# Edge logits in a three-layer graph transformer: products by VectorE in the accumulation banks, sums by ScalarE

## The diff under test

VectorE multiplies in place: two operations per tile, each over two chunks (2 x 129 columns of one bank). ScalarE then reads each chunk from the bank with a scaled copy that also sums it into logit_c. The next tile's products and the softmax wait for ScalarE's new semaphore a_l where they waited for a_v. GpSimd's gathers still wait for a_v. ScalarE's new step stands behind its node steps and in front of the activation that writes hT. The wait for hr_in counts 16 for every load of a slot; the old expression counted 5 for each step of one tile.

```diff
@@ layer_end
-            done = [... for k in range(4)] + [(a_v, NT * (l + 1)), (soft_dve, 6 * NG * (l + 1))]
+            done = [... for k in range(4)] + [(a_l, NT * (l + 1)), (soft_dve, 6 * NG * (l + 1))]
@@ TensorE, softmax transpose
-                        pe.wait_ge(a_v, count(b0, GROUP_FIRST[g + 1] - 1))
+                        pe.wait_ge(a_l, count(b0, GROUP_FIRST[g + 1] - 1))
@@ TensorE, logit products
-                            pe.wait_ge(a_v, count(b0, t - 1))
+                            pe.wait_ge(a_l, count(b0, t - 1))
@@ TensorE, aggregation
-                        pe.wait_ge(hr_in[t % 3], slot_count(in_slot(3, t % 3, l), t, t % 3, 3))
+                        pe.wait_ge(hr_in[t % 3], in_slot(3, t % 3, l) + 16 * (t // 3 + 1))
@@ ScalarE, between the node steps and the activation that writes hT
+                    if on(2):
+                        t = i - 2
+                        act.wait_ge(a_v, count(b0, t))
+                        for j in range(J):
+                            op = nc.scalar.activation(junk[:, j, :], bank[3 + j // 2][:, (j % 2) * (D + 1):(j % 2 + 1) * (D + 1)],
+                                                      ACT.Copy, scale=float(D) ** -0.5, accum_out=logit_c[:, t * J + j:t * J + j + 1])
+                        op.then_inc(a_l, 1)
@@ VectorE
-                        if t:
-                            dve.wait_ge(a_v, count(b0, t - 1))
-                        for j in range(J):
-                            op = nc.vector.tensor_tensor_reduce(
-                                out=junk[:, j, :], in0=bank[3 + j // 2][:, (j % 2) * (D + 1):(j % 2 + 1) * (D + 1)],
-                                in1=er[:, k4, j, :], scale=float(D) ** -0.5, scalar=0.0, op0=ALU.mult, op1=ALU.add,
-                                accum_out=logit_c[:, t * J + j:t * J + j + 1])
+                        for n in range(2):
+                            ps = bank[3 + n][:, 0:2 * (D + 1)].rearrange("p (j f) -> p j f", j=2)
+                            op = nc.vector.tensor_tensor(ps, ps, er[:, k4, 2 * n:2 * n + 2, :], ALU.mult)
                         op.then_inc(a_v, 1)
```

More of the change, by code:

```diff
@@ L612, in gnn_program @@
         ah_out = [sem(f"ah_out{k}") for k in range(4)]
-        a_e, a_v = sem("A_pe"), sem("A_dve")
+        a_e, a_v, a_l = sem("A_pe"), sem("A_dve"), sem("A_act")
         b_e, b_v = ([sem(f"B_{w}{n}") for n in range(m)] for w, m in (("pe", 3), ("dve", 3)))
@@ L649, in layer_end @@
         def layer_end(l):
-            done = [(ah_out[k], in_slot(4, k, l + 1)) for k in range(4)] + [(a_v, NT * (l + 1)), (soft_dve, 6 * NG * (l + 1))]
+            done = [(ah_out[k], in_slot(4, k, l + 1)) for k in range(4)] + [(a_l, NT * (l + 1)), (soft_dve, 6 * NG * (l + 1))]
             if l == LAYERS - 1:
```

## What the kernel has to compute

```python
logits = jnp.sum(q[dst] * k[src], axis=-1) * (1.0 / jnp.sqrt(d))
m = segment_max(logits, dst)
e = jnp.exp(logits - m[dst])
z = segment_sum(e, dst)
alpha = e / jnp.maximum(z[dst], 1e-16)
agg = segment_sum(alpha[:, None] * v[src], dst)
h = agg + skip          # relu between layers
```

## Baseline

| | us |
|---|---|
| median of 3 runs (2819.07 to 2823.8) | 2822.13 |
| the profiled execution: its time | 2822.06 |
| its span in the trace | 2820.1 |
| TensorE matmuls busy | 2244.6 (80%) |
| TensorE weight loads busy | 1754.3 (62%) |
| VectorE busy | 1996.6 (71%) |
| ScalarE busy | 1439.2 (51%) |
| GpSimd busy | 1506.1 (53%) |
| line 1658, 588 reductions, busy | 134.9 |

### Its profile

How to read it: one execution, slowest core, us unless ns; L and a number is a source line. 1 busy time by engine, 2 the same in 40 slices (tenths; PEclk the granted TensorE clock), 3 DMA queues, 4 the chain that set the end, 5 groups by cost and what they waited for, 6 DMA issues and landing times. The chain is left out here.

```text
span 2820.1 us, 55290 instructions
## 1 busy us (share of the span) xinstructions
PE 2244.6 (80%) x14133; PEld 1754.3 (62%) x14133; DVE 1996.6 (71%) x9954; ACT 1439.2 (51%) x3039; POOL 1506.1 (53%) x1577
## 2 busy tenths in 40 slices
PE   0699999999888888866888777688877988847763
PEld 0577777777777777755656555565555766647663
DVE  3466676679778888765676765677776988758774
ACT  0377777788566666652333343233334765603332
POOL 1777777702777777417554204644501544545776
PEclk9999999999999999987899898899989988859886
DMA  6367766655455555455666444665643544445552
GB/s 77 94 164 181 178 173 181 176 161 150 127 140 145 145 146 145 113 77 151 167 180 173 143 126 118 170 172 166 180 130 103 165 137 132 136 112 170 172 159 82
DMA packets 633576, 410.19 MB, mean 145 GB/s; under 512 B 155896, under 2 KB 563551, under 8 KB 633371
## 3 DMA queue, kind: packets, MB, share of 16 engines
q1 hardware_dynamic: 573397, 330.57, 42.9%
q0 software_dynamic: 50176, 75.81, 11.3%
q10 hardware_dynamic: 9798, 1.42, 0.6%
HBM read 213.77 MB, written 195.34 MB: 145 GB/s over the span
## 5 line engine op out<-in xcount | busy, mean ns | idle before, releaser
L990 POOL DMA_INDIRECT er<-u,gi x588 | 557.3, 948 | 779.7 <-DMA gi<-srcslot_d 356.4
L446 ACT ACTIVATE ob<-zb,fbias,ri 128x128 f32<-128x128 f32 x784 | 320.7, 481 | 14.9 <-DMA out_rows<-ob 14.2
L700 DVE SCALAR_TENSOR_TENSOR g1T<-bseg,g1T,bank 128x128 f32<-128x128 uint8 x567 | 195.3, 345 | 122.5 <-PE bank L1210 111.9
L972 POOL DMA_INDIRECT er<-in_x,gi x196 | 185.3, 945 | 168.8 <-DMA gm<-in_xsrc_idx 104.3
L412 ACT ACTIVATE xT<-bank 128x512 f32<-128x512 f32 x196 | 117.0, 597 | 286.7 <-PE bank L350 279.9
L952 POOL DMA_INDIRECT er<-in_x,gi x196 | 189.1, 965 | 122.9 <-DMA slotv<-in_slot_ids 60.9
L1003 POOL DMA_INDIRECT out_rows<-e,gi x196 | 191.2, 976 | 111.7 <-issue 103.5
L499 DVE TENSOR_TENSOR zb<-bank,x 128x512 f32<-128x512 f32 x196 | 133.9, 683 | 148.6 <-PE bank L362 70.4
L684 DVE TENSOR_SCALAR sel<-bseg,ordcol,alpha_c 128x128 f32<-128x128 uint8 x588 | 179.5, 356 | 72.5 <-DMA bseg<-seg_d 71.6
L362 PEld LDWEIGHTS bank<-ws_s,h2T 128*128 128x128 f32 x1568 | 221.7, 204 | 10.3
L955 POOL DMA_INDIRECT map_d<-slotv,gm x196 | 194.0, 990 | 59.7 <-issue 53.9
(11 more groups left out here) (237 smaller groups left out, 5353.9 us busy)
## 6 DMA issues: line engine op xcount, KB each, us to landing
xr<-in_x SPq DMA_DIRECT2D x196, 256.0 KB
u<-e SPq DMA_DIRECT2D x196, 256.0 KB, 2.8
out_rows<-ob SPq DMA_DIRECT2D x196, 256.0 KB
hs_d<-er SPq DMA_DIRECT2D x147, 256.0 KB, 2.6
u<-r SPq DMA_DIRECT2D x98, 256.0 KB
hr<-hs_d SPq DMA_DIRECT2D x98, 256.0 KB, 3.2
bseg<-seg_d SPq DMA_DIRECT2D x147, 128.0 KB
msg_d<-mrow SPq DMA_DIRECT2D x49, 256.0 KB
```

The costliest lines, as they stand in the source:

```text
L446: op = nc.scalar.activation(ob[:, k, j, :], zb[:, u % 4, j, :], ACT.Identity, scale=ri[:, u % 4, 0, j:j + 1], bias=fbias[:, u % 4, j:j + 1])
L700: nc.vector.scalar_tensor_tensor(g1T[:, k, j * P:(j + 1) * P], segs[:, j, 1, :], before, ps[:, j * P:(j + 1) * P], ALU.mult, ALU.add).then ...
L990: gp.indirect_dma_start(er[:, k, j, 0:D], None, U[l], bass.IndirectOffsetOnAxis(gi[:, k, j:j + 1], 0)).then_inc(ag_in[k], 16)
```

## Expected

The prediction took a loop walked in order, paced by TensorE in the last layer and by waits for hT in the first two; 2822 + 100 + 110 was given as about 3025 us, predicted 3020, range 2950 to 3095.

## On the chip

New time over old: 1.0536, so slower.

The changed kernel takes 2973.44 us (median of 8 runs, 2961.66 to 2988.36) beside 2822.97 us for the kernel before (8 runs, 2814.78 to 2826.77): 1.0536 times the time, 95% interval 1.0511 to 1.0562, or +150.5 us. The profiled execution has a span of 2979.3 us, 159.2 us above the profiled one of before (2820.1); its time, 2981.12 us, is one of the longer ones.

A forecast was written before the change was run, and what follows sets the result against it.

The forecast's parts named there:

- Last layer, TensorE waits for ScalarE behind h2T: Last layer: logit products wait for h2T and ScalarE's four sums, 2.5 us in each of 49 iterations, about +100 us net.
- 25 us hidden in the softmax steps: Last layer: softmax steps, on which TensorE waits anyway in some 20 iterations, hide perhaps 25 of 123 us.
- the four activations of 128 elements: ScalarE's four 128x128 activations, 1.64 us, taken as the estimate for four sums, accumulator reading not counted.
- First two layers, hT comes behind products and sums: First two layers: hT up to 2.5 us later, counted as 1.5 us in 2 x 37 iterations, +110 us.
- the slack of VectorE's start: First two layers: VectorE's start has slack against its products, so 1.5 us counted where hT comes up to 2.5 later.
- What VectorE saves lies off the path: VectorE saves 0.1 to 0.2 us a tile, off the path that sets the time.
- The rival that ScalarE's sums fit into its idle time: Only VectorE's 0.1 to 0.2 us for each of 49 last-layer tiles would count: near 2812 us; faster 3%.

## Review

### Why the prediction was right in direction and mechanism, and a third too high in size

The main cause of the +150.5 us: after the change TensorE may write a tile's logit products only when ScalarE has read the tile before, and ScalarE reads it at the end of its iteration, in the last layer behind its last node step, the activation that writes h2T. With a second pair of banks in the last layer alone the excess there fell from 83 to 6 us, ScalarE's work and place unchanged. The second cause: in the first two layers the sums, which wait for VectorE, stand in front of the activation that writes hT. Four activations of the same kind on a constant tile, with the old release of the banks, cost 43 us in that place and nothing measurable behind it (ratio 1.0003). Both act through TensorE's idle time, and a lower granted clock came with it: of the 162 us that the three layers took longer in the profiles, 92 are idle time of TensorE and 70 the same matmuls taking longer.

**Last layer, TensorE waits for ScalarE behind h2T: right, and near in the sum partly by luck.** The prediction said that the products start only after h2T and the four sums, 2.5 us later in each of 49 iterations, 25 us hidden in the softmax steps, +100 us in sum. The trace has h2T, sums, products in this order, a wait of 1.9 us and +83 us. Three errors met. The wait was shorter because the four sums take 1.14 us and not the 1.64 us of the four activations of 128 elements that served as estimate (pitch 0.25 us and not 0.39). It was not counted that the clock falls with the gap: 12 iterations took 1.64 us more for the same work, 20 us, and with the sums cut to one activation, at a gap of 1.13 us, there was none of them. And the full price was put on 49 iterations, but the node tiles run out: the 13 distances between tiles that hold no node work lost 7 us in all, where 2.5 us each would be 33. The 19 with node work and without a softmax step lost 2.8 us each. The 16 with both lost 23 us where 2.5 us each would be 40, so about 17 us were hidden where the prediction had 25.

**First two layers, hT comes behind products and sums: right, and mis-sized.** The prediction had 1.5 us in 74 iterations, +110 us. Measured were 54 us behind the first 13 tiles in one profile and 37 us in another of the same code, and of these only 23 and 26 us are idle time of TensorE; the rest is the lower clock, for which the prediction had no term. The sums were 0.5 us too long in the estimate. And new waits hid in old ones: in iterations with a softmax step the loss was 0.4 us, in the others 1.0, and TensorE's waits for VectorE's softmax steps fell by 19 us. What the slack of VectorE's start, which the prediction named, hid beyond that was not measured apart.

**The iterations in front of the aggregation: left out.** The prediction counted nothing for the first 13 tiles of each of these layers. They lost 24 us by the release of the banks. With the old release and the same load on ScalarE they were as fast as before (63.1 and 63.7 us beside 66.0 and 64.0), and with one sum in place of four nearly so (66.4 and 65.0), the in-place products kept.

**What VectorE saves lies off the path: right.** Its products take 0.76 us a tile where the reductions took 0.93, and in the last layer, where it was busy 27.8 of 29.0 us in five iterations with node work, it now idles with TensorE. The rival that ScalarE's sums fit into its idle time is right about the load alone: activations of the same kind behind hT, reading no bank, left the time where it was (2814.5 beside 2812.6). What the change lacked was an order and a second set of banks.

The range, 2950 to 3095, held the time, and the likeliest value, 3020, was 47 us too high. The prediction's own terms add up to 2822 + 100 + 110 = 3032 and not to the 3025 that it gives; this doesn't matter beside the errors above. That the total came within 2% is in part luck, since too long a sum and too many iterations were set against the lower clock and the 13 tiles.

### What to carry to other kernels

When the reading of a bank moves to another engine, ask where in that engine's program order the reading stands, and who waits for the bank; the work itself can be free. Here 588 added activations that read no bank cost nothing measurable behind what others waited for and 43 us in front of it, and the sums as changed cost 150 us together with the release of single-buffered banks. Put a step that waits for another engine behind the steps whose inputs are ready, and give the banks that it frees a second set before it becomes the releaser. The length still counts: with one sum in place of four, in the same place and with the same release, the cost was 50 us and not 150. To estimate it, take an instruction of the same form: four activations with scale and bias from tiles went at a pitch of 0.39 us, the sums at 0.25. And count the iterations that really hold the work: here 13 of the last layer's 48 distances had no node tile, and lost 0.6 us each where those with node work lost 1.4 to 2.8.

### What was not expected of the hardware

In the last layer, in iterations with node work and without a wait for the softmax, TensorE's granted clock stayed at 1.00 with a gap of 1.13 us in each 7.08 us. With a gap of 1.9 us it stayed at 1.00 in two of five (7.85 us each) and fell to a mean of 0.82 in three (9.49 us each): the same work then took 1.64 us more, nearly as much as the gap. In the first two layers two executions of the same code had the same added idle time of TensorE, 36 us, and lost 43 and 24 us by longer matmuls. And a sum through ScalarE's accumulated output is two instructions in the trace, the activation (0.28 us) and the reading of the accumulator (0.21 us), at a pitch of 0.25 us for 129 columns, hardly longer than the 0.21 us of VectorE's multiply-and-sum of the same columns.
